# Softplus combined in PSUM, five state buffers and an earlier, tighter schedule of the operand preparation in a selective scan kernel

## The diff under test

The softplus is put together in other places. ScalarE makes e = exp(-|z|) in SBUF as before. VectorE adds max(z, 0) + e as before. Then ScalarE writes w = 1 + e over z in PSUM (w_of), VectorE forms w - 1 - (max(z, 0) + e) from it in one operation (less_v), ScalarE takes ln w in PSUM (ln_of), and VectorE subtracts, which gives dt (dt_of). The pass that made w - 1 on ScalarE, both passes of GpSimd and the buffer w_z are gone; e_z takes over w_z's other uses. The states get five buffers. B's three parts are peeled in slots 4 and 5 instead of 3 to 5, u's in slots 6 to 8 instead of 7 to 9; GpSimd's u = dt * x of the second half moves from slot 6 to slot 5; B's scratch write and reads are issued at slot 5 instead of 6, and u's scratch writes by ScalarE at the end of slot 8, its first read by SyncE at slot 8 instead of 9.

```diff
--- before.py
+++ after.py
@@ -46,6 +46,7 @@
 LAG = 3
+STATES = 5
@@ -121,7 +122,6 @@
         e_z = sb("e_z", [P, H, LC])
-        w_z = sb("w_z", [P, H, LC])
         dtt = [sb(f"dtt{k}", [P, H, LC]) for k in range(2)]
@@ -131,12 +131,12 @@
         decay = [sb(f"decay{g}", [P, NLS, G, LS]) for g in range(STREAMS)]
-        states = [sb(f"states{k}", [P, G, LS]) for k in range(4)]
+        states = [sb(f"states{k}", [P, G, LS]) for k in range(STATES)]
         past = sb("past", [P, 2, G])
...
         xs = [sb(f"xs{k}", [P, LT, D]) for k in range(2)]
-        xnt = w_z[:, 1].rearrange("p (h l) -> p h l", h=H)
+        xnt = e_z[:, 1].rearrange("p (h l) -> p h l", h=H)
         stats = sb("stats", [P, LT, 6])
...
@@ -206,12 +206,6 @@
-            def u_save(c, q):
-                sp.wait_ge(u3_ok[q], c + 1)
-                t0 = c * LT + q * QT
-                sp.dma_start(u_scr[t0:t0 + QT].rearrange("t c p d -> p (t c) d"),
-                             u_parts[q][:].rearrange("p t c d -> p (t c) d")).then_inc(u_out[q], 16)
@@ -237,16 +231,14 @@
                     c_load(i, 1, 2, "prod_ok", unit(prev, UPC + 1) + 1 if exists(prev) else None)
-                if s == 6 and exists(nxt):
+                if s == 5 and exists(nxt):
                     b_save(nxt)
...
                     c_load(nxt, 0, 0, "prod_ok", unit(i, 5) + 1)
-                if s == 9 and exists(nxt):
-                    u_save(nxt, 0)
-                    u_save(nxt, 1)
+                if s == 8 and exists(nxt):
                     u_load(nxt, 0)
...
@@ -310,21 +300,6 @@
-            def minus_err(c, h):
-                n = 2 * c + h
-                pool.wait_ge(S["v_ok"], n + 1)
-                pool.wait_ge(S["t_ok"], n + 1)
-                d = dtt[c % 2][:, h, :]
-                nc.gpsimd.tensor_tensor(d, d, e_z[:, h, :], ALU.subtract).then_inc(S["q_ok"], 1)
-            def dt_of(c, h):
-                n = 2 * c + h
-                pool.wait_ge(S["ln_ok"], n + 1)
-                pool.wait_ge(S["q_ok"], n + 1)
-                d = dtt[c % 2][:, h, :]
-                nc.gpsimd.tensor_tensor(d, d, w_z[:, h, :], ALU.add).then_inc(S["dt_ok"], 1)
@@ -342,12 +317,8 @@
             def prep(c, k):
-                if k in (1, 4):
-                    minus_err(c, k // 4)
-                if k in (2, 5):
-                    dt_of(c, k // 5)
-                if k in (3, 6):
-                    u_of(c, k // 6)
+                if k in (3, 5):
+                    u_of(c, (k - 3) // 2)
                 if k == 7:
@@ -370,7 +341,7 @@
                 else:
-                    end = states[unit(i, s) % 4][:, :, LS - 1]
+                    end = states[unit(i, s) % STATES][:, :, LS - 1]
                     if c == 0:
...
@@ -428,24 +399,21 @@
                 if c:
-                    act.wait_ge(S["q_ok"], n - 1)
+                    act.wait_ge(S["w_ok"], n - 1)
+                if h and c >= 3:
+                    act.wait_ge(S["ffn_ps"], 2 * (c - 3) + 2)
                 nc.scalar.activation(e_z[:, h, :], misc[h][:], ACT.Abs).then_inc(S["abs_z"], 1)
...
                 nc.scalar.activation(e_z[:, h, :], e_z[:, h, :], ACT.Exp, scale=-1.0).then_inc(S["exp_z"], 1)
-                if c:
-                    act.wait_ge(S["dt_ok"], n - 1)
-                if h and c >= 3:
-                    act.wait_ge(S["ffn_ps"], 2 * (c - 3) + 2)
-                act.wait_ge(S["exp_z"], n + 1)
-                nc.scalar.activation(w_z[:, h, :], e_z[:, h, :], ACT.Identity, bias=1.0).then_inc(S["w_ok"], 1)
-            def log_z(c, h):
-                n = 2 * c + h
-                act.wait_ge(S["w_ok"], n + 1)
-                act.wait_ge(S["t_ok"], n + 1)
-                nc.scalar.activation(e_z[:, h, :], w_z[:, h, :], ACT.Identity, bias=-1.0).then_inc(S["v_ok"], 1)
-                nc.scalar.activation(w_z[:, h, :], w_z[:, h, :], ACT.Ln).then_inc(S["ln_ok"], 1)
+            def w_of(c, h):
+                act.wait_ge(S["t_ok"], 2 * c + h + 1)
+                nc.scalar.activation(misc[h][:], e_z[:, h, :], ACT.Identity, bias=1.0).then_inc(S["w_ok"], 1)
+            def ln_of(c, h):
+                act.wait_ge(S["q_ok"], 2 * c + h + 1)
+                nc.scalar.activation(misc[h][:], misc[h][:], ACT.Ln).then_inc(S["ln_ok"], 1)
@@ -457,6 +425,12 @@
+            def u_save(c, q):
+                act.wait_ge(u3_ok[q], c + 1)
+                t0 = c * LT + q * QT
+                act.dma_start(u_scr[t0:t0 + QT].rearrange("t c p d -> p (t c) d"),
+                              u_parts[q][:].rearrange("p t c d -> p (t c) d")).then_inc(u_out[q], 16)
@@ -477,30 +451,34 @@
                     exp_z(c, 0)
-                if k == 1:
-                    log_z(c, 0)
+                if k in (1, 3):
+                    w_of(c, k // 3)
+                if k in (2, 4):
+                    ln_of(c, k // 4)
                 if k == 2:
                     exp_z(c, 1)
-                if k == 3:
+                if k == 4:
                     b_part(c, 0, "b_ps", c + 1, "b1_ok")
-                    log_z(c, 1)
+                if k == 5:
+                    b_part(c, 2, "brest_ps", 2 * c + 2, "b3_ok")
+                if k == 7:
+                    for q in range(2):
+                        u_part(c, q, 0, S["ut_ps"], 2 * c + q + 1, u1_ok[q])
+                if k == 8:
+                    act.wait_ge(S["aarg_ok"], c + 1)
+                    nc.scalar.activation(a_first[c % 2][:], a_first[c % 2][:], ACT.Exp).then_inc(S["afirst_ok"], 1)
+            def prep_end(c, k):
                 if k == 4:
                     b_part(c, 1, "brest_ps", 2 * c + 1, "b2_ok")
-                if k == 5:
-                    b_part(c, 2, "brest_ps", 2 * c + 2, "b3_ok")
+                if k == 7:
+                    for q in range(2):
+                        u_part(c, q, 1, S["urest_ps"], 4 * c + q + 1, u2_ok[q])
                 if k == 8:
                     for q in range(2):
-                        u_part(c, q, 0, S["ut_ps"], 2 * c + q + 1, u1_ok[q])
-                    act.wait_ge(S["aarg_ok"], c + 1)
-                    nc.scalar.activation(a_first[c % 2][:], a_first[c % 2][:], ACT.Exp).then_inc(S["afirst_ok"], 1)
-            def prep_end(c, k):
-                if k == 8:
+                        u_part(c, q, 2, S["urest_ps"], 4 * c + q + 3, u3_ok[q])
                     for q in range(2):
-                        u_part(c, q, 1, S["urest_ps"], 4 * c + q + 1, u2_ok[q])
-                if k == 9:
-                    for q in range(2):
-                        u_part(c, q, 2, S["urest_ps"], 4 * c + q + 3, u3_ok[q])
+                        u_save(c, q)
...
@@ -591,10 +569,10 @@
                     dve.wait_ge(S["first_ok"], taken(i, s))
-                if n >= 4:
-                    dve.wait_ge(S["y_ok"], n - 3)
+                if n >= STATES:
+                    dve.wait_ge(S["y_ok"], n - STATES + 1)
                 nc.vector.tensor_tensor_scan(
-                    out=states[n % 4][:].rearrange("p g l -> p (g l)"),
+                    out=states[n % STATES][:].rearrange("p g l -> p (g l)"),
                     data0=decay[g][:, ls].rearrange("p g l -> p (g l)"),
@@ -607,9 +585,25 @@
+            def less_v(c, h):
+                dve.wait_ge(S["w_ok"], 2 * c + h + 1)
+                d = dtt[c % 2][:, h, :]
+                nc.vector.scalar_tensor_tensor(d, misc[h][:], -1.0, d, ALU.add, ALU.subtract).then_inc(S["q_ok"], 1)
+            def dt_of(c, h):
+                dve.wait_ge(S["ln_ok"], 2 * c + h + 1)
+                d = dtt[c % 2][:, h, :]
+                nc.vector.tensor_tensor(d, misc[h][:], d, ALU.subtract).then_inc(S["dt_ok"], 1)
             def prep(c, k, place):
-                if (k, place) in ((0, 1), (2, 2)):
-                    positive(c, k // 2)
+                for h in range(H):
+                    if (k, place) == ((0, 2), (2, 3))[h]:
+                        positive(c, h)
+                    if (k, place) == ((1, 2), (3, 2))[h]:
+                        less_v(c, h)
+                    if (k, place) == ((2, 2), (4, 2))[h]:
+                        dt_of(c, h)
...
@@ -794,22 +788,15 @@
                     z_of(c, 1)
-                if k == 2:
-                    pe.wait_ge(S["t_ok"], 2 * c + 1)
+                if k == 3:
+                    pe.wait_ge(S["dt_ok"], 2 * c + 1)
                     for t in range(LT):
...
                     last.then_inc(S["b_ps"], 1)
-                if k == 3:
-                    if c == 0:
-                        pe.wait_ge(S["minus_ok"], 1)
-                    less_b(c, 0)
-                if k == 4:
-                    less_b(c, 1)
-                if k == 7:
+                if k == 6:
                     pe.wait_ge(S["u_ok"], 2 * c + 2)
                     pe.wait_ge(S["b3_ok"], c + 1)
-                    pe.wait_ge(S["t_ok"], 2 * c + 2)
                     for q in range(2):
@@ -819,8 +806,12 @@
-            def rest_of_u(c, k, j):
-                if k == 8:
```

(52 more changed lines are left out.)

## The computation

```python
# x: (4, 2048, 256)
proj = x @ x_proj_w.T + x_proj_b                     # 64 + 16 + 16 columns
dt_r, Bm, C = jnp.split(proj, [D_RANK, D_RANK + N], axis=-1)
dt = jax.nn.softplus(dt_r @ dt_proj_w.T + dt_proj_b)
A = -jnp.exp(A_log)
dA = jnp.exp(jnp.einsum('bld,dn->bldn', dt, A))
dBX = (dt * x)[..., None] * Bm[:, :, None, :]
# linear recurrence along l:  h[l] = dA[l] * h[l-1] + dBX[l]
y = jnp.einsum('bldn,bln->bld', h, C)
x = layernorm(x + y)
out = layernorm(x + (x @ (ternary(weight) * alpha).T + bias))
```

## Where the time went without the edit

| | |
|---|---|
| median of 3 runs | 941.34 us (940.79 to 942.59) |
| the profiled execution, its time | 938.4 us |
| its span | 936.6 us |
| busy: PE, DVE, ACT, POOL | 725.6, 730.1, 594.3, 805.9 us |
| scans (DVE), 256 of 2283 ns | 583.8 us |
| products with C (POOL), 256 of 2360 ns | 604.0 us |
| DMA queue, packet time as a share of 16 engines' span | 62.3% |
| mean granted clock of TensorE | 0.931 |

### Profiler output for the unedited kernel

One profiled execution on the slowest core, in us unless ns is written; L12 is line 12 of the kernel. 1 busy time (PEld: TensorE's weight loads), 2 busy tenths in 40 slices (PEclk: granted clock), 3 DMA queues, 4 the chain that ended last, 5 costly groups with the idle time before them and its releaser, 6 DMA issues. The chain is left out here.

```text
span 936.6 us, 19707 instructions
## 1 busy us (share of the span) xinstructions
PE 725.6 (77%) x7170; PEld 604.2 (65%) x7170; DVE 730.1 (78%) x886; ACT 594.3 (63%) x1141; POOL 805.9 (86%) x808
## 2 busy tenths in 40 slices
PE   3357689697887969788696978879696977969685
PEld 1156577576766757676676767667575866757663
DVE  5048788888787878878787787878889887879982
ACT  4555666667675666767566676756667776665623
POOL 1159898999989899998989999898999999899881
PEclk8559999998999989999998999989999999999997
DMA  2595939495684929377492947749294875829301
GB/s 65 116 204 117 241 88 196 111 206 155 130 251 108 258 46 244 121 169 210 102 255 65 218 137 165 216 105 254 59 224 135 199 183 124 232 65 233 133 1 45
DMA packets 157059, 144.86 MB, mean 155 GB/s; under 512 B 85986, under 2 KB 128292, under 8 KB 156964
## 3 DMA queue, kind: packets, MB, share of 16 engines
q1 hardware_dynamic: 156964, 143.62, 62.3%
HBM read 119.98 MB, written 23.59 MB: 153 GB/s over the span
## 5 line engine op out<-in xcount | busy, mean ns | idle before, releaser
L596 DVE TENSOR_TENSOR_SCAN states<-decay,dbx 128x1024 f32<-128x1024 f32 x256 | 583.8, 2283 | 83.8 <-PE dbx L739 32.3
L404 POOL TENSOR_TENSOR states<-states,c_all 128x1024 f32<-128x1024 f32 x256 | 604.0, 2360 | 21.5 <-DVE states L596 1.6
L739 PE MATMUL dbx<-b_diag,u_stack 128*128 128x64 bf16 x4096 | 292.5, 255 | 109.8 <-DVE states L596 86.1
L739 PEld LDWEIGHTS dbx<-b_diag,u_stack 128*128 128x128 bf16 x4096 | 258.4, 127 | 165.2 <-DVE states L596 105.7
L422 ACT ACTIVATE decay<-dtt,a_neg 128x508 f32<-128x508 f32 x512 | 333.8, 706 | 0.0
L754 PE MATMUL y<-ident,states 128*128 128x128 f32 x2048 | 288.9, 287 | 9.1 <-DVE xs L618 9.0
L754 PEld LDWEIGHTS y<-ident,states 128*128 128x128 f32 x2048 | 242.1, 151 | 10.8 <-issue 10.1
L518 ACT ACTIVATE xs<-xs,shift,rstd 128x256 f32<-128x256 f32 x128 | 69.6, 591 | 49.0 <-POOL shift L362 48.9
L583 DVE TENSOR_TENSOR dbx<-dbx,past 128x8 f32<-128x8 f32 x240 | 39.1, 163 | 67.0 <-POOL past L376 33.5
L458 ACT ACTIVATE u_parts<-misc 128x512 bf16<-128x512 f32 x96 | 51.7, 584 | 52.5 <-PE misc L817 52.4
L376 POOL TENSOR_TENSOR past<-a_first,states 128x8 f32<-128x8 f32 x192 | 41.3, 215 | 42.2 <-DVE states L596 41.9
(11 more groups left out here) (62 smaller groups left out, 496.1 us busy)
## 6 DMA issues: line engine op xcount, KB each, us to landing
c_all<-c_scr SPq DMA_DIRECT2D x128, 512.0 KB, 8.3
u_stack<-u_scr SPq DMA_DIRECT2D x256, 128.0 KB, 7.2
u_scr<-u_parts SPq DMA_DIRECT2D x32, 384.0 KB, 3.7
xt<-in_x_t SPq DMA_DIRECT2D x16, 512.0 KB, 13.5
xs<-in_x SPq DMA_DIRECT2D x16, 512.0 KB, 12.6
out_y<-xs SPq DMA_DIRECT2D x16, 512.0 KB, 7.0
b_diag<-b_scr SPq DMA_DIRECT2D x256, 8.0 KB
b_scr<-b_parts SPq DMA_DIRECT2D x64, 32.0 KB, 1.9
```

What stands on the lines that cost most here:

```text
L404: nc.gpsimd.tensor_tensor(hs[:], hs[:], c_all[:, g // H, ls], ALU.mult).then_inc(S["prod_ok"], 1)
L596: nc.vector.tensor_tensor_scan(out=states[n % 4][:].rearrange("p g l -> p (g l)"), data0=decay[g][:, ls].rearrange("p g l -> p (g l)"), da ...
L739: last = nc.tensor.matmul(dbx[n % 2][:, b, :, k::LS // BL].rearrange("p g l -> p l g"), u_stack[c % 2][:, blk, h * P:(h + 1) * P], b_diag[ ...
```

## Timing with the edit

Faster: a run takes 6.2% less time than it did.

The kernel took 881.4 us (median of 4 runs, 877.9 to 888.2) against 942.0 us of the kernel before in the same comparison: a ratio of 0.938 (95% interval 0.933 to 0.943), some 60 us less. The range of the prediction holds it; the sum had 45 us. Medians and ranges here are over all executions of a kernel, while ratios leave out those in the chip's slower state.

A forecast was written before the change was run, and what follows sets the result against it. GpSimd was taken to set the pace, at 56.6 us a chunk; 56.6 - 2.8 - 2.2 - 0.5 + 2.7 = 53.8, times 16 chunks 45 us off 941, gave 897 us, with 874 to 922 us 8 times in 10.

The forecast's parts named there:

- The range of the prediction: Whole kernel: 874 to 922 us, held to contain the time 8 times in 10, around 897 us.
- the sum: Whole kernel: 56.6 - 2.8 - 2.2 - 0.5 + 2.7 = 53.8 us a chunk, 45 us off 941 over 16 chunks.
- GpSimd sets the pace before.: Steady state of the kernel before: GpSimd busy 92.7% of the time, 52.5 us of a 56.6 us chunk.
- VectorE becomes the busiest, at 2.7 us more a chunk.: Softplus on VectorE: four added PSUM operations at 0.69 us each take it from 47.1 to 49.8 us a chunk.
- The wait for GpSimd's past (2.8 us a chunk) goes.: VectorE's wait for past: a lighter GpSimd no longer lags, removing most of 2.8 us a chunk.
- The fifth buffer gives 2.2 us a chunk, 35 us in all.: States buffers: one more unit of slack for the transposes removes most of VectorE's 2.2 us wait a chunk.
- The wait for the exponential (1.5) stays, that for dbx loses 0.5.: VectorE's other waits: exponential stays at 1.5 us a chunk; dbx, at 1.9, loses 0.5 as TensorE is freed of late products.
- The slots of u and ScalarE's scratch writes lie off the path and count zero.: u's preparation: earlier peels, slots 6 to 8 and scratch writes by ScalarE change the time by zero.
- The danger: the tighter handovers stop TensorE and VectorE in turn: Squeezed peels and ScalarE-VectorE handovers: dbx wait grows from 1.9 to some 8 us a chunk, time near 960 us; slower 0.09.

## Afterwards

### Why the time fell, and what the prediction had right and wrong

The main cause is a pair, and neither half alone gives the 60 us. GpSimd is relieved of four passes of 1.27 us a chunk, and u reaches u_stack early enough that the faster kernel hardly waits for it. u_stack is TensorE's operand; u gets there through scratch memory in HBM, by a write and then reads, and in the chunks read below this trip takes 15 to 17 us of a period of 50 to 55. Four kernels show the pair:

| | u in the old slots | u in the new slots |
|---|---|---|
| GpSimd does the softplus | 938.6 to 942.0 us (before) | 909.0 us, ratio 0.971 |
| VectorE does it | 934.0 us, ratio 0.997 | 881.4 us, ratio 0.938 (after) |

The two mixed kernels hold the other parts of the change (five buffers, B's slots, ScalarE's writes), so the first row's 30 us (938.6 to 909.0 in one comparison) are of all these together. The second row differs by u's slots alone: 53 us. The second column differs by who does the softplus and its order: 28 us. The first column does not say what the relief alone is worth with u late: its two kernels also differ in who writes u and what the write meets (below), and with half of the relief alone the kernel before took 912.4 us, 26 us less.

- *GpSimd sets the pace before.* Right in the main. It was busy 92.1% of eight whole chunks; with two of its four passes simply left out of the kernel before, the time fell by 26 us for 41 us of its work; with everything of the change but its relief it was busy 96.6% and the kernel took 909.0 us.
- *VectorE becomes the busiest, at 2.7 us more a chunk.* Right in kind, too large: it went from 44.9 to 46.6 us a chunk, 1.7 more. A new pass that sits between the short add and the scan that waits for it moves the scan by 0.43 us and not by 0.68, as 0.24 us passed there anyway.
- *The wait for GpSimd's past (2.8 us a chunk) goes.* Right: nothing is left of it.
- *The fifth buffer gives 2.2 us a chunk, 35 us in all.* Wrong. With four buffers the changed kernel took 881.7 us. VectorE's wait for the transposes was 1.3 us a chunk with four and under 0.1 with five, but its whole idle time was 29.2 us in eight chunks with four and 30.4 with five: it waited longer for the decays (5.0 against 1.3) and for rows of x (3.5 against 0). The two intervals (0.933 to 0.943 and 0.937 to 0.948) leave room for some microseconds, not for 35.
- *The wait for the exponential (1.5) stays, that for dbx loses 0.5.* Together they fell from 3.6 to 1.5 us a chunk. What stays is one wait in slot 0: it is counted to dbx (1.13 us) now and seems to be what was counted to the exponential before, as the pass was moved behind the add. What went is another wait for dbx behind u's transposes and peels, where TensorE stood for 3.5 us a chunk before and 0.5 after. Here the sum was too small.
- *The slots of u and ScalarE's scratch writes lie off the path and count zero.* Wrong, and the largest error. u back in its old slots cost 53 us; the writes issued by SyncE in slot 8 cost 67 us, and the kernel was then no faster than before. The step that failed was to read a wait of almost nothing (0.6 us in eight chunks for u_stack before) as room to spare. In the chunks read, the trip of u from the write to the next chunk's first fill took 15.3 us in the kernel before (462.36 to 477.63 us) with no wait to be seen, and 16.3 and 16.8 us in the two kernels that waited for it. It fitted because the chunk was slow. The prediction made the chunk shorter and kept the trip out of the sum. Part of the 53 us may be the write's landing and not its slot: it took 3.7 us where SyncE issued it 5.3 us behind two large broadcasts (before), and 7.2 where ScalarE issued it together with them.
- Such a wait can be paid again in part: in the kernel with the old slots TensorE's granted clock was 0.50 behind one of 2.7 us, and the fill and the transposes behind it took 3.5 us in place of 1.9. In its eight chunks six of these pairs were slower than elsewhere, and two were not. This was in no term of the prediction either.
- That it is the trip, and not the place of u's work on TensorE and ScalarE, shows in the kernel with the old slots whose reads took the rows of the chunk before and so didn't wait for the write: 887.6 us against 934.0, with the same bytes moved from the same slots.
- *The danger: the tighter handovers stop TensorE and VectorE in turn, and VectorE's wait for dbx grows from 1.9 to some 8 us a chunk.* It did not come: that wait was 1.35 us a chunk after.
- The whole: the period fell from 54.7 to 50.4 us, 4.3 where the sum had 2.8. VectorE's idle time fell by 6.0 us a chunk (the sum had 5.5) and its work grew by 1.7 (the sum had 2.7). So the predicted 45 us were right in sign and a quarter too small, and near by luck in part: 35 us were put down to a buffer that is worth nothing that could be measured, and nothing to the two moves without which the kernel would have stayed at 934 or 948 us.

Left open: how the 30 us of the first row divide among u's slots, B's slots, the order of the passes on ScalarE and VectorE, and the room to lag that the fifth buffer gives a late GpSimd. No kernel with GpSimd's full relief and everything else as before was tried, and none before with five buffers.

The Trainium skill, "GPSIMD Engine Reference", section "Engine selection", puts GpSimd at about half of VectorE's speed for elementwise work on two inputs. This trace agrees: a pass over two inputs of 128 x 512 fp32 took 1273 ns on GpSimd before and 676 to 678 ns on VectorE after, there with one input in PSUM.

### What to carry to other kernels

When the busiest engine is relieved, list every trip that starts and ends inside one period and does not get shorter with the relief (here a write to scratch memory, its landing, the reads and theirs, some 16 us) and compare it with the slots that it spans at the new pace; a trip without a wait at the old pace can be the next limit. Issue such a write from an engine that reaches it first and ahead of large transfers, and test each part of a change in the changed kernel as well: the relief of GpSimd was worth 28 us with u early, while with u late the kernel that had it took 934.0 us and the kernel before 938.6. A wait that goes with an added buffer is a gain only if nothing else catches the engine that runs ahead.

### What the runs showed of the hardware

The landing of u's scratch write (a median over 32, 384 KB each in the profile's list of DMA issues) went with what was issued next to it. These are, in turn, the kernel before, the kernel after, the one with the old slots, the one in which SyncE writes, and the one with the old slots and early reads:

```profile
u_scr<-u_parts SPq DMA_DIRECT2D x32, 384.0 KB, 3.7
```
```profile
u_scr<-u_parts ACTq DMA_DIRECT2D x32, 384.0 KB, 3.8
```
```profile
u_scr<-u_parts ACTq DMA_DIRECT2D x32, 384.0 KB, 7.2
```
```profile
u_scr<-u_parts SPq DMA_DIRECT2D x32, 384.0 KB, 7.0
```
```profile
u_scr<-u_parts ACTq DMA_DIRECT2D x32, 384.0 KB, 13.1
```

The moments of issue are those of one chunk of each kernel. Issued 5.3 us behind two 512 KB broadcasts the write landed in 3.7 us, and 4 us ahead of them in 3.8; issued within 1 us of them, by either engine, in 7.0 to 7.2; and among the broadcasts and u's own reads in 13.1. A queue of its own on ScalarE did not shield it; what ScalarE's issue gave was the earlier moment. The Trainium skill, "DMA: Bandwidth & Descriptors", section "Issuing engines are not separate DMA queues", says that transfers of all issuing engines run on the same 16 DMA engines and interleave; by these five numbers the runs agree. The same section has it that issuing from several engines only saves the sequencer's time, which is usually small; here the place in SyncE's line, behind reads and broadcasts that took it 10 us and more to issue, was worth 67 us of 881, and the measurement decides.

TensorE's granted clock was 1.00, then 0.50 after a standstill of 2.71 us, and the next fill took 1.89 us for 1.06 (the kernel with u in its old slots). In the kernel after, the fill in the same place of the chunk read has no wait ahead of it and takes 1.06 us. So a late DMA can cost TensorE its wait and up to 1.5 us more: of the eight waits of 2.2 to 3.1 us in that kernel's eight chunks, four were followed by a fill of 1.89 us, one by 1.23 and three by 1.07.

The last thing I had not expected is the cheap pass on VectorE: between a short add and the scan that waits for it, a 0.68 us pass costs 0.43 us.
